# Group steps from behind own tile 7, the x and u pieces staged in a chunk slot, own tiles and steps in even alternation

**Profiler page.** The page is one execution under the profiler, slowest core; times in us unless marked ns, Lnnn a source line. Parts: engine busy times, 40 slices in busy tenths (PEclk is TensorE's granted clock), DMA queues, the critical chain, the costliest instruction groups (busy, mean ns, idle before and its releaser), DMA issues.

```text
span 401.0 us, 5450 instructions; the slowest of 8 cores (392.4 to 401.0 us)
## 1 busy us (share of the span) xinstructions
PE 304.8 (76%) x2068; PEld 263.1 (66%) x2068; DVE 279.0 (70%) x450; ACT 235.2 (59%) x318; POOL 123.3 (31%) x126
## 2 busy tenths in 40 slices
PE   0652474681999799988999979996788897999760
PEld 0431263570898687967999967885677867789450
DVE  1761534984388998898998899965986734486641
ACT  4343725652588877968899877755553434266210
POOL 5061322651052215622233210640466413110211
PEclk9965557987799999999999999998999999899965
DMA  8999997659589999999999999799399834300000
GB/s 212 325 298 337 303 328 270 217 138 322 194 265 325 328 333 295 354 324 327 344 313 347 323 347 350 274 291 330 133 293 346 312 132 174 126 2 2 1 3 31
DMA packets 20803, 99.93 MB, mean 249 GB/s; under 512 B 2018, under 2 KB 2274, under 8 KB 14370
## 3 DMA queue, kind: packets, MB, share of 16 engines
q0 software_dynamic: 9024, 57.02, 41.3%
q1 hardware_dynamic: 11746, 42.49, 33.1%
HBM read 99.24 MB, written 0.26 MB: 248 GB/s over the span
## 4 chain that ended last, share of the span: by engine, by line
PE 48%; DVE 16%; DMA 11%; SPq 9%; issue 6%; ACT 5%; POOL 4%; POOLq 0%; ACTq 0%; DVEq 0%
PE turned L504 16%; PE acc_groups L525 16%; DVE adj_lo L746 8%; PE acc_own L464 8%; DMA own_chunks<-adj_own 7%; SPq L410 4%; DMA gathered_rows<-adj_part,list 4%; SPq L411 3%; ACT adj_hi L649 3%; PE acc_own L538 2%; ACT x_own L658 1%; PE acc_own L557 1%; DVE in_tile L824 1%; PE small L603 1%; POOL gathered_rows L1042 1%
## 5 line engine op out<-in xcount | busy, mean ns | idle before, releaser
L649 ACT ACTIVATE adj_hi<-turned 128x1024 fp32r<-128x1024 f32 x96 | 98.0, 1023 | 80.9 <-PE turned L504 50.3
L746 DVE TENSOR_TENSOR adj_lo<-turned,adj_hi 128x1024 fp32r<-128x1024 f32 x96 | 116.6, 1219 | 41.5 <-ACT adj_hi L649 41.2
L504 PE MATMUL turned<-ident,gathered_rows 128*128 128x128 f32 x768 | 107.4, 286 | 37.0 <-DVE adj_lo L746 27.7
L504 PEld LDWEIGHTS turned<-ident,gathered_rows 128*128 128x128 f32 x768 | 90.7, 147 | 52.6 <-DVE adj_lo L746 26.0
L525 PE MATMUL acc_groups<-adj_hi,rhs_layer 128*128 128x256 f32 x384 | 106.8, 309 | 0.0
L1042 POOL DMA_INDIRECT gathered_rows<-adj_part,list x48 | 51.8, 1080 | 177.4 <-PE turned L504 131.8
L746 DVE TENSOR_TENSOR adj_lo<-own_chunks,adj_hi 128x1024 fp32r<-128x1024 f32 x68 | 86.0, 1265 | 28.2 <-ACT adj_hi L649 27.6
L525 PE MATMUL acc_groups<-adj_lo,rhs_layer 128*128 128x256 f32 x384 | 98.4, 288 | 0.0
L658 ACT ACTIVATE x_own<-own_chunks 128x1024 bf16<-128x1024 f32 x64 | 67.2, 1050 | 22.9 <-DMA own_chunks<-adj_own 22.8
L464 PE MATMUL acc_own<-adj_hi,rhs_layer 128*128 128x512 f32 x128 | 48.7, 466 | 38.2 <-DVE adj_lo L746 38.1
L525 PEld LDWEIGHTS acc_groups<-adj_hi,rhs_layer 128*128 128x128 f32 x384 | 75.6, 197 | 0.3 <-DVE adj_lo L746 0.3
(11 more groups left out here) (115 smaller groups left out, 230.9 us busy)
## 6 DMA issues: line engine op xcount, KB each, us to landing
own_chunks<-adj_own SPq DMA_DIRECT2D x15, 2048.0 KB, 21.9
own_chunks<-adj_own_own SPq DMA_DIRECT2D x2, 2048.0 KB, 13.9
gathered_rows<-u_tiles SPq DMA_DIRECT2D x8, 256.0 KB, 22.5
adj_late<-x_tiles SPq DMA_DIRECT2D x8, 256.0 KB, 22.1
own_chunks<-adj_own SPq DMA_DIRECT2D x4, 512.0 KB, 7.9
gathered_rows<-adj_part,list POOLq DMA_INDIRECT x48, 11.6
x_own<-x_own SPq DMA_DIRECT2D x1, 256.0 KB, 3.7
out<-x_own SPq DMA_DIRECT2D x2, 128.0 KB, 1.9
```

The lines of the kernel that those rows point to most:

```text
L504: last = nc.tensor.transpose(turned[:, n % 2, at:at + P], ring[:, slot_of(part), s, col:col + P], ident[:])
L649: nc.scalar.activation(hi[:, n % BUFS, :], source, ACT.Copy).then_inc(hi_act, 1)
L746: nc.vector.tensor_tensor(lo[:, n % BUFS, :], source, hi_f[:, n % BUFS, :], ALU.subtract).then_inc(lo_made, 1)
```

**Old kernel.**

| what | value |
|---|---|
| median time of three runs | 404.83 us |
| the profiled execution | 402.71 us, span 401.0 us on its slowest core |
| spans of the 8 cores | 392.4 to 401.0 us |
| TensorE (matmul) busy | 304.8 us, 76% |
| VectorE busy | 279.0 us, 70% |
| ScalarE busy | 235.2 us, 59% |
| GpSimd busy | 123.3 us, 31% |
| moved by DMA | 99.93 MB, mean 249 GB/s |

**Reference program.**

```python
x_drop = x * (u >= 0.1) / 0.9
x = layernorm(x + adj @ x_drop)               # layer 0
a = adj + eye
d = sum(a, axis=1) ** -0.5                    # 0 where infinite
h = x @ W + b
x = layernorm(x + relu(d[:, None] * (a @ (d[:, None] * h))))   # layer 1, symmetric norm
```

**Modification.** The u pieces move from ring slot 0 to chunk slot 2. The first chunks use slots 0 and 1 in turn; chunk 4 is the first in slot 2 and waits for all 8 pieces of rhs_layer0. All three ring slots are free from the start. Pieces 1 to 3 are issued behind chunk 0 and pieces 4 to 7 behind chunk 1. The first list is built behind own tile 2, 8 group steps come between own tiles 7 and 8, one more ahead of own tile 12, then steps and own tiles alternate evenly until 67 steps stand ahead of own tile 63. The last stage takes two late own pairs (1 before) and has the own term at its head.

```diff
--- before.py
+++ after.py
@@ -38,9 +38,7 @@
 CHUNK = 4
 BUFS = 4
 PIECES = 8
-PIECES_AFTER = {0: [1], 1: [2, 3], 2: [4, 5, 6, 7]}
-MASKED_AT = [-1, 4, 8, 9, 11, 12, 13, 14]
-PIECES_AT = [-1, 5, 9, 10, 12, 13, 14, 15]
+PIECES_AFTER = {0: [1, 2, 3], 1: [4, 5, 6, 7]}
 
 LIST_PARTS = [[4], [4, 4], [6, 6], [6, 6], [6, 6, 4], [6, 6]]
 LIST_BLOCKS = [sum(parts) for parts in LIST_PARTS]
@@ -48,21 +46,22 @@
 PART = 6
 CLOSING = 5
 SURE_GROUPS = 6
-GROUPS_FROM = 11
-STEPS_BY_OWN_END = 64
+OWN_ALONE = 12
+OWN_END = 67
+PACED = {(0, 3): 9}
 
 FINISH_STEPS = [(0, "fold"), (1, "absorb"), (1, "powers"), (2, "normalise"), (2, "turn x1"), (4, "keep x1T"),
-                (3, "project"), (6, "scale h"), (7, "rhs1")]
+                (3, "project"), (5, "scale h"), (6, "rhs1")]
 
 OWN_BLOCKS = 2
-OWN_FROM = 3
-FINISH_AT = [22, 38, 55, 68, 74, 80, 86]
+OWN_FROM = 4
+FINISH_AT = [26, 40, 58, 70, 75, 80, 85]
 LATE_SLOTS = 8
 LATE_RHS = 6
-LATE_AT = {0: 65, 1: 67, 2: 70, 3: 88, 4: 94}
-LATE_OWN_AT = [76, 78, 83]
-LATE_GATHERED_AT = {0: 24, 1: 28, 2: 65, 3: 66, 4: 68, 5: 72}
-LAST_OWN = len(LATE_OWN_AT)
+LATE_AT = {0: 70, 1: 72, 2: 74, 3: 79, 4: 94}
+LATE_OWN_AT = [82, 84]
+LATE_GATHERED_AT = {0: 28, 1: 32, 2: 68, 3: 70, 4: 72, 5: 74}
+LAST_OWN = (2, 3)
 
 fp32, fp32r = mybir.dt.float32, mybir.dt.float32r
 int32, bf16 = mybir.dt.int32, mybir.dt.bfloat16
@@ -72,7 +71,7 @@
 
 
 def rounded_by_act(t):
-    return t % 5 not in (1, 3) if t < GROUPS_FROM else t % 5 != 2
+    return t % 5 not in (1, 3) if t < OWN_ALONE else t % 5 != 2
 
 
 def finish(j, k, after):
@@ -86,66 +85,90 @@
     return g if g < OWN_FROM else g + OWN_BLOCKS
 
 
+def steps_before(t, tiles):
+
+    if t < 8:
+        return 0
+    return 8 if t < OWN_ALONE else 9 + (t - OWN_ALONE) * (OWN_END - 9) // (tiles - 1 - OWN_ALONE)
+
+
 def plan_first(tiles, own_tiles):
 
     bsteps = tiles // STEP
     blocks = len(LIST_BLOCKS)
...
+    order, n = [], 0
+    for t in range(tiles):
+        while n < steps_before(t, tiles):
+            order.append(("group",) + divmod(n, bsteps))
+            n += 1
+        order.append(("own", t))
+    order += [("group",) + divmod(k, bsteps) for k in range(n, SURE_GROUPS * bsteps)]
+    after = defaultdict(list)
+
+    def own(t):
+        return after["own", t]
+
+    def step(n):
+        return after[("group",) + divmod(n, bsteps)]
+
+    def finish_own(j, k):
+        for offset, part in FINISH_STEPS:
+            step(k + offset).append((part, j))
+
+
+    before = [("mask", 0), ("piece", 0)]
+    own(2).extend([("list", 0), ("count", 0), ("place", 0), ("onehots", 0, 0), ("enter", 0, 0), ("read list", 0),
+                   ("gather", 0, 0), ("gather", 0, 1)])
+    own(3).extend([("mask", 1), ("piece", 1), ("mask", 2), ("piece", 2)])
+    own(4).extend([("mask", 3), ("piece", 3)])
+    for i in range(4, PIECES):
+        step(i).append(("mask", i))
+        step(i + 1).append(("piece", i))
+    step(6).append(("gather", 0, 2))
+
+
+    read = [None]
+    for i in range(1, blocks):
+        at = order.index(("own", LIST_FROM[i + 1] - 1))
+        after[order[at]] += [("list", i), ("count", i)]
         at += 1
...
+        after[order[at]].append(("place", i))
+        at += i not in (1, blocks - 1)
         for k in range(len(LIST_PARTS[i])):
+            after[order[at]].append(("onehots", i, k))
             at += 1
...
+            after[order[at]].append(("enter", i, k))
+        after[order[at]].append(("read list", i))
+        read.append(at)
+
+    step(OWN_END + 1).extend([("evict", OWN_FROM), ("evict", OWN_FROM + 1)])
     for g in range(SURE_GROUPS - 1):
...
+        step(bsteps * (g + 1)).insert(0, ("evict", j_of(g)))
         for s in range(S):
...
+            step(min(LATE_AT[g] + s, SURE_GROUPS * bsteps - 1)).append(("late", g, s))
     for j, k in enumerate(FINISH_AT):
...
+        finish_own(j, k)
+    for t, k in enumerate(LATE_OWN_AT):
+        step(k).append(("late own", t))
+
+
+    for e in range(3, SURE_GROUPS * PARTS):
+        g = e // PARTS
+        at = order.index(("group",) + divmod(bsteps // PARTS * (e - 2) - 3, bsteps))
+        if e == 3:
+            own(OWN_ALONE - 3).append(("gather", 0, 3))
+        elif at > read[min(g, CLOSING)]:
+            after[order[at]].insert(0, ("gather",) + divmod(e, PARTS))
+        else:
+            after[order[read[min(g, CLOSING)]]].append(("gather",) + divmod(e, PARTS))
     for g in range(SURE_GROUPS):
...
+        step(LATE_GATHERED_AT[g]).append(("gather late", g))
+        step(FINISH_AT[j_of(g - 2)] + 4 if g > 1 else 12 + 8 * g).append(("gather x", g))
+
+    plan = before
+    for item in order:
+        plan.append(item)
+        plan += after[item]
     return plan
 
 
@@ -169,9 +192,9 @@
 def plan_last(g):
 
     j = j_of(g)
-    return [("evict", j), ("fold", j), ("late own", LAST_OWN), ("absorb", j), ("powers", j),
-            ("last late", g, 0), ("normalise", j), ("turn x1", j), ("last late", g, 1), ("keep x1T", j), ("project", j),
-            ("own term",), ("scale h", j), ("rhs1", j)]
+    return [("evict", j), ("own term",), ("fold", j)] + [("late own", pair) for pair in LAST_OWN] + [
+        ("absorb", j), ("powers", j), ("last late", g, 0), ("normalise", j), ("turn x1", j), ("last late", g, 1),
+        ("keep x1T", j), ("project", j), ("scale h", j), ("rhs1", j)]
 
 
 STEPS = ("own", "group", "late", "last late")
@@ -242,7 +265,7 @@
         late = sb("adj_late", [P, CHUNK, OWN])
         hi_f = hi[:].bitcast(fp32)
 
-        drop = ring[:, 0, :, :].rearrange("p s (t d) -> p (s t) d", d=D)
+        drop = chunks[:, CHUNK_SLOTS - 1, :, :].rearrange("p s (t d) -> p (s t) d", d=D)
         xt = late[:].rearrange("p s (t d) -> p (s t) d", d=D)
 
         x1_own = sb("x1_own", [P, OT, D])
@@ -364,20 +387,30 @@
         def late_tile(g, s):
 
             slot = late_slot(g, s)
-            return late[:, slot, :] if slot < CHUNK else chunks[:, 0, slot - CHUNK, :]
+            return late[:, slot, :] if slot < CHUNK else chunks[:, chunk_slot(CHUNKS - 1), slot - CHUNK, :]
 
         def late_step(tile):
 
             g, s = divmod(tile, S)
             return step["late", g, s]
 
+        def chunk_slot(c):
+
+            return c % (CHUNK_SLOTS - 1) if c < 2 * (CHUNK_SLOTS - 1) else (c - CHUNK_SLOTS + 1) % CHUNK_SLOTS
+
+        def chunk_before(c):
+
+            return max((x for x in range(c) if chunk_slot(x) == chunk_slot(c)), default=None)
+
         def own_tile(t):
 
-            return chunks[:, t // CHUNK % CHUNK_SLOTS, t % CHUNK, :]
+            return chunks[:, chunk_slot(t // CHUNK), t % CHUNK, :]
 
         def own_tile_in(t):
             c = t // CHUNK
-            return (chunk_in[c % CHUNK_SLOTS], 16 * ((c - 1) // CHUNK_SLOTS + 1)) if c else (first_in[t], 16)
+            if c == 0:
+                return first_in[t], 16
+            return chunk_in[chunk_slot(c)], 16 * sum(chunk_slot(x) == chunk_slot(c) for x in range(1, c + 1))
 
         def piece_tiles(i):
             return slice(i * PT, (i + 1) * PT)
@@ -398,7 +431,7 @@
 
         def slot_of(part):
 
-            return (SLOTS - 1 - part) % SLOTS
+            return part % SLOTS
 
         block = ctx.enter_context(nc.Block())
 
@@ -411,17 +444,20 @@
                 sp.dma_start(xt[:, tiles, :], x_tiles[:, tiles, :]).then_inc(x_in[i], 16)
 
             def chunk(c):
-                if c >= CHUNK_SLOTS:
-
-                    used = CHUNK * (c - CHUNK_SLOTS + 1)
+                if chunk_before(c) is not None:
+
+                    used = CHUNK * (chunk_before(c) + 1)
                     sp.wait_ge(lo_made, step["own", used - 1] + 1)
                     sp.wait_ge(sized, used)
+                elif c >= CHUNK_SLOTS:
+
+                    sp.wait_ge(rhs0_made, PIECES)
                 if c < CHUNKS:
                     rows = adj_own[c * CHUNK * P:(c + 1) * CHUNK * P, :].rearrange("(k p) r -> p k r", p=P)
                 else:
                     rows = adj_own_own[:, (c - CHUNKS) * CHUNK:(c - CHUNKS + 1) * CHUNK, :]
                 if c:
-                    sp.dma_start(chunks[:, c % CHUNK_SLOTS, :, :], rows).then_inc(chunk_in[c % CHUNK_SLOTS], 16)
+                    sp.dma_start(chunks[:, chunk_slot(c), :, :], rows).then_inc(chunk_in[chunk_slot(c)], 16)
                 else:
 
                     for k in range(CHUNK):
@@ -433,7 +469,6 @@
                 for i in PIECES_AFTER.get(c, []):
                     piece(i)
                 if c == 0:
-                    sp.dma_start(not_own_sb[:], not_own).then_inc(not_own_in, 16)
                     sp.dma_start(wb[0:D, :], w).then_inc(w_in, 16)
                     sp.dma_start(wb[D:D + 1, :], b).then_inc(w_in, 16)
                 if c == CHUNKS:
@@ -720,6 +755,7 @@
                     act.wait_ge(layer1_done, half + 1)
                     nc.scalar.activation(acc_own_sb[:, half, :], acc1[:, half, :], ACT.Copy).then_inc(end_evicted, 1)
 
+            act.dma_start(not_own_sb[:], not_own).then_inc(not_own_in, 16)
```

(23 more changed lines are left out.)

**Predicted.** Behind 110 us DMA and TensorE were taken as near their limits, ahead of it waits left DMA idle; 404.8 - 10 (ramp) - 1 (end) = 394 us, rounded up to 395 us, range 386 to 405 us.

**After the run.** New time over old: 1.036, so slower.

The kernel became slower: 418.51 us (median of 10 runs, 415.18 to 424.97) against 404.42 us for the kernel before in the same rounds (10 runs). The ratio is 1.036, 95% interval 1.032 to 1.040. It was put beside the kernel before once more, in a later comparison on one chip: 418.33 against 406.42 us, ratio 1.031 (1.025 to 1.038). The ratios leave out executions in a slower state of the chip, among them the two highest of the changed kernel, 421.42 and 424.97 us.

The account below looks back on a forecast made before the run.

Parts of the forecast that it names:

- The 16.42 us wait should go.: Ahead of 110 us: freeing all ring slots removes the 16.42 us chain wait for the first part going to slot 0.
- What is won is at most the idle DMA, 15.6 us; 10 us of it stay.: Stretches 60 to 90 and 100 to 110 us: at most 15.6 us idle DMA won, a third given back, leaving 10.
- Rounded up for what the even alternation may cost in new waits: Alternation of steps and own tiles: the sum of 394 us was rounded up to 395 us for possible new waits.
- Chunks 4 and 5 are issued behind own tile 11, and half of 28 us is lost.: Own tiles 16 and on wait for late chunks: 14 us lost, giving 408 us; slower by over 2% had chance 0.09.
- 1 us won at the end: At the end: own term, 1.81 us, moves to TensorE's eviction wait, but a second late own pair enters; 1 us won.
- Three steps fewer behind the own tiles count as nothing: Behind the own tiles: three fewer group steps are left, counted as nothing because TensorE is full there.

**Why the prediction was wrong.**

The prediction was 395 us (386 to 405) and faster; measured were 418.5 us, 14 us slower than before. **The main cause is the new order, not the new slots: it puts three pieces of GpSimd's and VectorE's side work where the large tiles have to wait for them.** With only three placements moved (the third gathered part issued behind piece 3, the finish of group 1 two steps later, the stages of list blocks 2 to 4, which build the lists of rows to gather, spread by two places), the same slots, early steps and even alternation took 398.8 us, where the changed kernel took 418.3 us and the kernel before 406.4 us in the same comparison.

1. *"The 16.42 us wait should go."* It is the one for the third gathered part, whose ring slot was blocked by the u pieces. The row was misread: 16.42 us is the time of that transfer on the chain, and TensorE waited for it only 9.3 us on the slowest core, 5.8 to 9.6 on the eight. And the wait did not go. The ring slot was free from the start, but GpSimd was told to gather the third part into it only behind group step 6, at 62 to 66 us and behind its work on the pieces. TensorE turns two steps ahead and wanted the part at 58 to 62 us: it waited 13.5 to 15.1 us. Issued at 37 to 45 us instead, behind piece 3, this part cost at most 2.0 us of waiting and the kernel took 407.2 us.

2. *"What is won is at most the idle DMA, 15.6 us; 10 us of it stay."* This step failed: the ramp, the stretch up to the 32nd of the 172 tiles that VectorE splits, won 0.3 us (109.0 against 109.2 us; in a second profile it lost 1.1). The idle time of the DMA engines was read as something that free slots fill by themselves. It is filled only when somebody issues: between 50 and 60 and between 60 and 70 us the DMA shares of the slowest core were 0.43 and 0.39; chunks 2 and 3 of the core's own tiles had been issued, chunk 4 waited for the pieces, and the next gathers stood later in GpSimd's order. With the third part early the same ramp was worth 8.6 us against the kernel before, so 10 us was not far off for a ramp without that wait. But with the changed kernel's ramp alone in front of the old order (the third part still late), the 1.1 us it had won at the 40th split did not last, and the kernel took 406.4 us, against 403.2 us of the kernel before in the same comparison.

3. *"Rounded up for what the even alternation may cost in new waits."* This step failed most: the term stood at about 1 us. It was 15.1 us, from 0.3 us early at the 32nd split over 18.5 us late at the 112th to 14.8 us late at the 172nd; this is the term that turned the sign. Two placements carry most of it. The finish of group 1 (the small work behind a finished group, with the powers on GpSimd) was moved from step 38 to step 40, so its powers fell behind a gather in GpSimd's order and VectorE stopped 3.51 us; with this finish alone two steps later again, the kernel took 410.4 us. The stages that build a list of rows to gather were set one place apart, so that 5 splits of large tiles instead of 13 stood within block 4; with the stages of blocks 2 to 4 alone spread by two places, the kernel took 406.5 us. With these two moved and the third part early, 5.6 us of the 15.1 stayed, most of them between the 72nd and the 80th split, and what makes these is open. The prediction read the diff of the order for its slots and its counts of steps, and not for what stands next to what on VectorE and GpSimd.

4. *"Chunks 4 and 5 are issued behind own tile 11, and half of 28 us is lost."* The time of that counter case, 408 us, lay nearer, but this is luck. The two chunks were indeed issued late, at 82 to 87 us, but in the changed kernel no own chunk was waited for behind own tile 12. With the ramp alone in front of the old order the wait did show, 2.8 to 5.3 us at own tile 16 on all cores; the 14 us were too much even there.

5. *"1 us won at the end."* The number came true: from the last split to the end of the span 21.3 us became 20.1 us. That the new last stage made it is not shown. The own term on the chain takes 0.94 us instead of 1.81, but with the old last stage behind the new ramp the same stretch took 20.0 us as well.

6. *"Three steps fewer behind the own tiles count as nothing."* Left open: 3.7 us of the loss came back behind the 112th split, and no run tells which of the moves there did it.

What each wait costs grows through TensorE's clock. Between 110 and 340 us the records have a median of 3.4 us at half clock (0.5 of full, 1.2 of 2.4 GHz) per core before and 29.0 us after, in stretches of 3.4 or 6.8 us that follow on waits of TensorE of 1 to 3.5 us. The four matmuls of an own tile take 1.71 us in such a stretch and 0.98 us outside, the eight turns of a group step 1.97 and 0.99 us. So the 25.6 us more cost at most 25.6 x (1 - 0.98 / 1.71) = 11 to 25.6 x (1 - 0.99 / 1.97) = 13 us, an estimate, if TensorE had worked all the time. Ahead of 110 us it is the other way: 51.2 us at half clock before and 44.4 after. The Trainium skill says that a hardware block sets TensorE's clock to half or full by how busy the engine has been of late ("TensorE: Matmul & The Clock Gate", Part 1); by that rule, the trace agrees: each half-clock stretch of the changed kernel between 110 and 340 us follows on a wait of TensorE of 1.5 to 3.4 us. How much of the 14 us is the waits and how much the clock behind them was not separated. Moving the third part alone gained 9 to 11 us; the half-clock time between 110 and 340 us stayed at 29.0 us, but ahead of 110 us it fell from 44.4 to 35.8 us. All three moves together brought the 29.0 us to 11.9.

**What to carry to other kernels.**

When an order of work is rewritten, go through it engine by engine: for each small operation that a large engine waits for, look at what stands before it on its own engine, above all an issue that has to wait for a slot. Work that serves a later stage (lists, finishes) needs enough large tiles between its steps, by count, to keep TensorE fed (7 instead of 5 in one list block gave 5.9 us back here). And a free slot wins only if its load is also issued early: with the slot free from the start and the issue late, TensorE waited 13.5 to 15.1 us for the load, longer than the 5.8 to 9.6 us with the slot held. Last, a transfer's time on the chain is not the wait for it: read the wait on the engine that needs the data.

**What the runs showed of the hardware.**

- Short waits of TensorE brought half clock, but the length of the longest does not tell when. On core 2 of the changed kernel TensorE waited 1.00, 1.53 and 2.27 us in the 10 us up to 138.4 us, and its clock was at half from 137.8 us for 3.4 us. A wait of 2.29 us on the same core up to 186.4 us brought none. The kernel before had waits of 1.16, 1.00 and 1.45 us between 169.9 and 179.7 us on core 0 and kept 1.00.
- Cores with the same program, each on its own rows, drifted apart. In one execution of the changed kernel core 2 took 402.3 us at a mean clock of 0.905 and core 1 416.3 us at 0.871. Core 1 was 3.8 us behind at the 32nd split and 12.6 us at the 152nd, with 34.7 us at half clock between 110 and 340 us against 20.5 us. It is not chance alone: core 1 took longer than core 2 in all twelve executions whose cores were recorded. What makes it so was not looked into.
- Idle DMA engines can be harmless: at a share of 0.47 between 240 and 250 us, TensorE, VectorE and ScalarE on that core waited for no DMA.
